# A fused attention and expert kernel on eight cores: x split by rows over two DMA queues, and one ctx on each

## The edit

Each slice of x (one batch, 128 rows of 1 KB) is loaded in two halves of 64 partitions, the lower half by SyncE and the upper by ScalarE, first for batch 0 and then for batch 1. Behind them SyncE loads ctx 0 and ScalarE ctx 1. Whoever waits for a slice of x now waits for both of its halves. SyncE has three issues ahead of the weights as before; ScalarE has three where it had one.

```diff
-            sp.dma_start(x_sb[:, 0, :], x_d[0]).then_inc(x_loaded[0], 16)
-            for b in range(BPC):
-                sp.dma_start(ctx_sb[:, b, :], ctx_d[b]).then_inc(ctx_loaded[b], 16)
+            for b in range(BPC):
+                sp.dma_start(x_sb[0:P // 2, b, :], x_d[b, 0:P // 2]).then_inc(x_loaded[b], 16)
+            sp.dma_start(ctx_sb[:, 0, :], ctx_d[0]).then_inc(ctx_loaded[0], 16)
             load_gu(0)
...
             def add_x(b):
 
-                pe.wait_ge(x_loaded[b], 16)
+                pe.wait_ge(x_loaded[b], 32)
                 nc.tensor.matmul(att_ps(b), ident[:], x_sb[:, b, :], start=True, stop=False)
...
-            act.dma_start(x_sb[:, 1, :], x_d[1]).then_inc(x_loaded[1], 16)
+            for b in range(BPC):
+                act.dma_start(x_sb[P // 2:P, b, :], x_d[b, P // 2:P]).then_inc(x_loaded[b], 16)
+            act.dma_start(ctx_sb[:, 1, :], ctx_d[1]).then_inc(ctx_loaded[1], 16)
             act.wait_ge(consts_ready, 1)
...
             for b in range(BPC):
-                dve.wait_ge(x_loaded[b], 16)
+                dve.wait_ge(x_loaded[b], 32)
                 statistics(b, x_sb[:, b, :], stats1, stats1_done)
```

## The computation

```python
def xattn(Q, K, V):                                   # Q = layernorm(x), K = V = ctx
    s = sigmoid(einsum('bdn,bdm->bnm', Q, K) / sqrt(128))
    return einsum('bvn,bnm->bvm', V, s)

x = x + xattn(layernorm(x), ctx, ctx)                 # x, ctx: (16, 128, 256) float32
x = x + ffn(layernorm(x), gate_weight, gate_up, down, alpha)
# ffn: 32 experts of inner size 96, softmax routing, the best 8 of each token,
# those under 0.05 dropped, the rest weighted and added: silu(g) * u, then down
```

## Baseline

| what | us |
|---|---|
| median of 3 runs (70.77, 76.86, 77.0) | 76.86 |
| time of the profiled execution | 70.96 |
| its span, slowest core (core 7) | 69.2 |
| spans of the 8 cores | 68.1 to 69.2 |
| TensorE busy with matmuls | 65.1 (94%) |
| VectorE, ScalarE, GpSimd busy | 47.2, 39.1, 39.3 |

### One profiled run, no edit

How to read it: one execution, slowest core, us unless ns; L and a number is a source line. 1 busy time by engine, 2 the same in 40 slices (tenths; PEclk the granted TensorE clock), 3 DMA queues, 4 the chain that set the end, 5 groups by cost and what they waited for, 6 DMA issues and landing times.

```text
span 69.2 us, 1312 instructions; the slowest of 8 cores (68.1 to 69.2 us)
## 1 busy us (share of the span) xinstructions
PE 65.1 (94%) x484; PEld 60.1 (87%) x484; DVE 47.2 (68%) x102; ACT 39.1 (56%) x67; POOL 39.3 (57%) x38
## 2 busy tenths in 40 slices
PE   3999999999999999999999999999999999999940
PEld 1277883599999999999999999999999999999930
DVE  1084248721898997999999999969997594640040
ACT  3502690699999978995096979393561933210000
POOL 4033007999999999999999999998000000000000
PEclk9999999999999999999999999999999999999998
DMA  0827899899999999999304030000000000000012
GB/s 0 232 66 133 297 400 308 303 265 334 332 345 336 348 342 348 295 345 329 133 9 152 25 132 0 0 0 9 0 0 0 0 0 0 0 9 0 0 65 87
DMA packets 4758, 10.34 MB, mean 150 GB/s; under 512 B 784, under 2 KB 1552, under 8 KB 4752
## 3 DMA queue, kind: packets, MB, share of 16 engines
q1 hardware_dynamic: 4464, 10.00, 45.2%
q10 hardware_dynamic: 288, 0.26, 1.1%
HBM read 9.99 MB, written 0.26 MB: 148 GB/s over the span
## 4 chain that ended last, share of the span: by engine, by line
PE 91%; DVE 3%; POOL 1%; issue 1%
PE gu_ps L382 50%; PE out_ps L396 25%; PE out_ps L407 4%; PE gu_ps L300 3%; PE gu_ps L314 3%; PE gu_ps L321 3%; PE out_ps L339 1%; PE out_ps L307 1%; POOL rstd L725 1%; DVE xn L552 1%; DVE stats L535 1%; PE out_ps L328 1%; DVE y_sb L715 1%; PE out_ps L348 0%; DVE zeros L669 0%
## 5 line engine op out<-in xcount | busy, mean ns | idle before, releaser
L382 PE MATMUL gu_ps<-xnt_s,gu_s 128*128 128x256 f32 x288 | 36.4, 284 | 0.0
L382 PEld LDWEIGHTS gu_ps<-xnt_s,gu_s 128*128 128x128 f32 x288 | 35.2, 192 | 0.0
L721 POOL TENSOR_TENSOR gu_s<-gu_raw,gu_s 128x512 fp32r<-128x512 f32 x24 | 33.4, 1428 | 0.0
L396 PE MATMUL out_ps<-down_s,hid_s 128*128 128x256 f32 x144 | 18.6, 283 | 0.0
L396 PEld LDWEIGHTS out_ps<-down_s,hid_s 128*128 128x128 f32 x144 | 17.9, 192 | 0.0
L439 ACT CAST gu_s<-gu_raw 128x1024 fp32r<-128x1024 f32 (+1 forms) x13 | 12.6, 979 | 0.0
L532 DVE TENSOR_TENSOR down_s<-down_raw,down_s 128x512 fp32r<-128x512 f32 x12 | 11.8, 1008 | 0.0
L480 ACT CAST hid_s<-gu_ps 128x512 fp32r<-128x512 f32 x10 | 5.9, 587 | 7.5 <-DVE gu_ps L662 7.5
L470 ACT ACTIVATE gu_ps<-gu_ps 128x512 f32<-128x512 f32 x10 | 5.9, 590 | 5.2 <-PE gu_ps L382 5.2
L654 DVE TENSOR_TENSOR gate_w<-gu_ps,cw 128x512 f32<-128x512 f32 x10 | 6.8, 680 | 2.2 <-ACT gu_ps L470 2.2
L662 DVE TENSOR_TENSOR gu_ps<-gu_ps,gate_w 128x512 f32<-128x512 f32 x10 | 7.0, 698 | 1.0 <-PE gu_ps L382 0.8
(11 more groups left out here) (72 smaller groups left out, 42.4 us busy)
## 6 DMA issues: line engine op xcount, KB each, us to landing
gu_raw<-in_gu SPq DMA_DIRECT2D x11, 512.0 KB, 10.9
down_raw<-in_down SPq DMA_DIRECT2D x12, 256.0 KB, 10.8
gu_raw<-in_gu SPq DMA_DIRECT2D x2, 256.0 KB, 6.5
ctx_sb<-in_ctx SPq DMA_DIRECT2D x2, 128.0 KB, 3.9
x_sb<-in_x SPq DMA_DIRECT2D x1, 128.0 KB, 2.8
x_sb<-in_x ACTq DMA_DIRECT2D x1, 128.0 KB, 3.0
out<-y_sb SPq DMA_DIRECT2D x1, 128.0 KB, 2.0
out<-y_sb ACTq DMA_DIRECT2D x1, 128.0 KB, 1.8
```

The lines of the kernel that those rows point to most:

```text
L382: last = nc.tensor.matmul(out[:, tile * TOK:(tile + 1) * TOK], gu_weights(s, i, m, half, tile), xnt_s[:, j, m, :], start=(n == 0), stop=(n ...
L396: last = nc.tensor.matmul(out_ps[:, t, 0:H], hid_s[:, s % HID_S_SLOTS, i, at:at + P], down_part(s, j)[:, tile * H:(tile + 1) * H], start=( ...
L721: return nc.gpsimd.tensor_tensor(out, whole, hi.bitcast(F32), ALU.subtract)
```

## On the chip

New time over old: 1.0335, so slower.

The changed kernel is slower. The ratio of its time to that of the kernel before is 1.0335, with a 95% interval of 1.0266 to 1.0404. In numbers: 73.08 and 73.29 us against 70.77 and 70.85 us. The profiled execution took 73.29 us.

The account below looks back on a forecast made before the run. The prediction took TensorE to bound the kernel from the first warm-up matmul on. Its terms on the path summed to 0, give or take 0.3 us, so it forecast 70.9 us, with a range of 70.2 to 77.2 us.

Parts of the forecast that it names:

- TensorE binds the kernel from its first warm-up product on: Kernel start: warm-up matmuls to 3.93 us, products putting x into the accumulator to 5.71, turning of ctx 0 without a gap.
- TensorE did not wait for ctx 1: Loads: ctx 1, third in its queue before, flew 5.0 us and may come sooner, but TensorE was not waiting for it.
- an earlier x 0 is worth nothing: First x slice: whole 0.1 to 0.3 us sooner, worth nothing on TensorE, which the warm-up holds until 3.93 us.
- the landing of x 1: Second x slice: issued about 0.43 us later, lands near 4.2 us; its statistics had started at 4.31.
- both slices in place at 3.56 us: Kernel before: both slices of x are in place when VectorE starts its statistics at 3.56 us.
- The landing of ctx 0: SyncE's third issue: slides from 1.17 to about 1.60 us, lands at 4.4; weight load at 5.09, so 0.7 us left.
- The rival that was named: Third transfer slow: ctx 0 takes 5.0 us, lands at 6.6, 1.1 us late; 72.0 us; slower by over 2%: 0.12.
- The second failed step: TensorE's rate: the prediction gave it no term of its own; the whole path summed to 0, give or take 0.3 us.

## Looking back

### Why the prediction was wrong

The prediction was no change (70.9 us, with 12% for slower by over 2%); the kernel became slower by 3.35% (interval 2.66% to 4.04%). The cause is the cut of each slice of x into two transfers. With the cut alone, and every byte on the queue that it had before, the kernel was slower by 3.14% (interval 2.19% to 4.09%); with ctx 1 moved to ScalarE's queue and the slices whole it took 70.99 and 71.25 us, as before. On core 7, compared with itself, the loss was made up of 1.45 us by the wait for x 1 and 0.71 us by TensorE's lower rate behind it. From slowest core to slowest core the statistics of the first attention began 2.33 us later (11.91 against 9.58), which is the whole distance of the two profiled executions, 73.29 and 70.96 us.

- That TensorE binds the kernel from its first warm-up product on was right for core 7 of the kernel before, where its chain is unbroken from 1.19 to 10.42 us, and for six others; what comes later at the turning of ctx 0 comes later at the end. That TensorE did not wait for ctx 1 did not hold on core 3, where it turned ctx 1 only at 7.07 us, when the transfer had landed.
- That an earlier x 0 is worth nothing was right. Its statistics began at 3.14 to 3.53 us on the eight cores, against 2.91 to 3.75, and TensorE began its product at 3.72 or 3.73, as on seven of the eight before.
- The step that failed is the landing of x 1: "goes out one issue later, so about 0.43 us, and lands near 4.2". It came at 5.0 to 5.9 us. The step took the flight of a whole slice (2.8 to 3.0 us) and the issue of a whole slice (0.38 to 0.43 us) for those of a half. Measured, an issue of 64 rows took 0.54 to 0.84 us and the last half of x 1 flew 3.6 to 4.5 us. With ctx and all weights held back until x was in place it still came at 5.0 to 5.5 us, so what is issued behind x does not make it late. (The prediction also had both slices in place at 3.56 us; x 1, issued at 0.75 with 3.0 us of flight, landed at 3.75. Nothing hung on that.)
- The landing of ctx 0 "at 4.4", 0.7 us ahead of its use, failed with it. Third in its queue and issued at 1.96 and not 1.60, it flew 3.8 to 4.9 us over the cores and landed at 5.8 to 6.9, so behind the 5.5 at which it had been turned, even where x 1 was the longer wait. On core 5, the slowest, it flew 4.9 us, was turned at 6.94, and was the wait that counted. The rival that was named (the third transfer of a queue is slow, 72.0 us) had this half of the mechanism and about half of the loss (1.1 of 2.3 us); on core 7, though, it was x 1 that was waited for.
- The second failed step is a term that the sum put at nothing, TensorE's rate. On core 7 the four products of the first scores took 1.71 us against 1.45, the second turning 0.43 against 0.22, and the next scores 1.11 against 0.87. On core 5 the granted clock was 1.00 until past 7.5 us and then 0.50 from 8.0 to 11.0 us, which is 1.2 of 2.4 GHz, after TensorE had been busy for 0.76 of the 2.00 us from 5.0 to 7.0. With the waits filled by products of zeros, and the data just as late, the stretch from the turning of ctx 0 to the statistics took 3.23 to 3.56 us on every core of the one execution profiled, against 3.35 to 4.97. How much of the whole time the filling gives back stays open, as it has no time that can be compared, and in its other executions 3 cores were still over 70.3 us.
- The forecast also read one core. Of the changed kernel's cores 15 of 32 had spans over 70.3 us and most of the rest lay near 69; of the kernel before 1 of 102 had. The slowest of eight cores sets the time, so a delay that strikes some cores in each execution is paid nearly whole.

Why two transfers of 64 KB end so much later than one of 128 KB is not settled. Cut across the columns, with all 128 partitions in each half, the issues of x fell back to 0.38 to 0.46 us and x 1 was in place a little sooner (4.2 to 5.3 us), but the kernel still took 73.33 us. That suggests that the 64 partitions have a part in it and the count of transfers another, but that cut also doubled the packets of x, and no run separates the two. The rate from 2.50 to 3.25 us was 294 to 351 GB/s over the cores with whole slices and 115 to 187 GB/s with halves.

It is not the bulk of x that is late. With everything behind x held back, 22 to 28 of the 32 increments of x 1's semaphore had come by 4.0 us and the last only at 4.97 to 5.49, and on every core four of the 256 packets took 1.17 to 1.95 us where the median took 0.046. The kernel before had such slow packets as well, none to four a core, but they fell on ctx 1, for which only core 3 waited. What holds these packets up, and why they fall on x once it is cut, no run shows.

The Trainium skill, in "DMA: Bandwidth & Descriptors", section "Queues, rings and completion order", has the increment of a transfer's semaphore land only after every earlier write of the DMA engine that makes it. The trace has 16 increments for a whole slice and 32 for two halves, and 32 more small packets for two more transfers; that the order of these writes is what holds x back is shown by no run here. Nor do the traces of the changed kernel tell which of the two halves came last, as both count on one semaphore; the profile puts it down to ScalarE's. With both halves of x 0 on SyncE's queue its second half flew 3.4 to 3.8 us, so it is not ScalarE's queue alone.

### What to carry to other kernels

Cutting a transfer of 128 KB at the start of this kernel over two queues did not bring the second slice sooner but 1.2 to 2.2 us later: read the issue and the flight of a transfer of the new shape from a trace before pricing it by the old one. The first data that TensorE needs should come in as few transfers as will carry them, and slack on the path should be counted against the slowest of all cores. Where TensorE has to wait early in a kernel, the price is the wait and the slower products after it, and some products of zeros in the gap can take away much of the second part; whether they pay in the whole time was not measured here.

### What was not expected of the hardware

- An issue of 64 partitions took longer (0.54 to 0.84 us) than one of 128 (0.38 to 0.43 us) and than one of 128 partitions with half of the columns (0.38 to 0.46 us). The issues of whole ctx slices right behind the halves took 0.56 to 0.60 us as well.
- With only the 256 KB of x in flight as four transfers, the DMA engines were busy for 0.09 to 0.23 of the time from 3.25 to 4.00 us and 0.01 to 0.16 from 4.0 to 5.0 us, and x 1 was still not complete. Four packets of 256 took 1.17 to 1.95 us, on every core.
- TensorE's rate is seen in the length of its products, and the granted clock of a window doesn't always show it. On core 7 of the changed kernel the clock reads 1.00 from 7.0 to 8.5 us, and there the pair of 128x128 products that turns ctx 0 took 0.43 us and the four 128x256 products of the first scores 1.71 us. At the higher rate, on the same core of the kernel before from 7.59 us on, such a pair took 0.22 us and four such products 0.87 us. At the start of every core the 128x512 products of zeros follow each other at 0.43 us, which is 512 columns at 1.2 GHz. The Trainium skill has the same two levels, 1.2 and 2.4 GHz, in "TensorE: Matmul & The Clock Gate", section "Part 1: The HAM clock gate (the "warmup" mystery)". The trace agrees.
